# A macaron block on eight cores: the row vector as a plain transfer on SyncE's queue, and key tile 7's low probabilities on GpSimd

## What was changed

`rows` now comes as an array of 128 equal rows, made on the host, by a plain transfer on SyncE's queue, behind the gate and up weights and ahead of kvu. Before, ScalarE's queue sent it as a broadcast read of one row. VectorE makes the low part of tile 3 alone for groups 0 to 13, and GpSimd makes that of tile 7. Groups 14 and 15 stay as they were.

```diff
-DVE_LOWS = (3, 7)
+DVE_LOWS = (3,)
...
                 for i, (c0, c1) in enumerate(GU_PIECES):
                     sp.dma_start(gu_raw[:, :, c0:c1], gu_in[:, :, c0:c1]).then_inc(ld.gu[i], 16)
+                sp.dma_start(rows[:, :], rows_in).then_inc(ld.rows, 16)
                 sp.dma_start(kvu[:, :, :, :], kvu_in).then_inc(ld.kvu, 16)
...
                 act.dma_start(scales[:, :, :], scales_in).then_inc(ld.scale, 16)
-                act.dma_start(rows[:, :], rows_in.partition_broadcast(P)).then_inc(ld.rows, 16)
...
                     if n >= 2:
                         context_out(n - 2)
-                    probabilities(n - 1, 7)
+                    if by_vector(n - 1, 7):
+                        probabilities(n - 1, 7)
...
-        "rows": np.concatenate([np.asarray(L0_attn_ln_g), np.asarray(L0_attn_ln_b), np.asarray(L0_ffn_down_s)]),
+        "rows": np.repeat(np.concatenate([np.asarray(L0_attn_ln_g), np.asarray(L0_attn_ln_b), np.asarray(L0_ffn_down_s)])[None], P, axis=0),
```

## The computation

```python
def ffn(x):                       # 704 inner columns, ternary weights with scales
    g = x @ gate_w.T * gate_s
    u = x @ up_w.T * up_s
    return (silu(g) * u) @ down_w.T * down_s

def attention(x):                 # 16 heads of 128 + 64 (rope), latent of 64
    q_nope, q_pe = split(x @ q_w.T)
    kv_lat, k_pe = split(x @ kv_down_w.T)
    k_nope, v = split((layernorm(kv_lat) * ln_g + ln_b) @ kv_up_w.T)
    scores = concat(q_nope, rope(q_pe)) . concat(k_nope, rope(k_pe)) / sqrt(192)
    return (softmax(scores) @ v) @ out_w.T

x = x + 0.5 * ffn(layernorm(x))
x = x + attention(layernorm(x))
x = x + 0.5 * ffn(layernorm(x))
```

## Where the time went without the edit

| quantity | value |
|---|---|
| median of 3 runs | 354.27 us (352.82 to 358.49) |
| profiled execution, its own time | 353.62 us |
| its span, slowest core | 351.7 us |
| spans of the other cores | 347.4 to 350.3 us |
| TensorE busy | 326.9 us (93%) |
| VectorE busy | 274.4 us (78%) |
| ScalarE busy | 230.6 us (66%) |
| GpSimd busy | 204.2 us (58%) |
| mean granted TensorE clock, slowest core | 0.974 |

### Profiler output for the unedited kernel

How to read it: one execution, slowest core, us unless ns; L and a number is a source line. 1 busy time by engine, 2 the same in 40 slices (tenths; PEclk the granted TensorE clock), 3 DMA queues, 4 the chain that set the end, 5 groups by cost and what they waited for, 6 DMA issues and landing times.

```text
span 351.7 us, 5649 instructions; the slowest of 8 cores (347.4 to 351.7 us)
## 1 busy us (share of the span) xinstructions
PE 326.9 (93%) x1860; PEld 258.3 (73%) x1860; DVE 274.4 (78%) x439; ACT 230.6 (66%) x423; POOL 204.2 (58%) x192
## 2 busy tenths in 40 slices
PE   5869896999969999999999999999998999889996
PEld 5747685888737777877877877877677777668986
DVE  3397979468896989889899899899999886755632
ACT  2616632252448888878879879879877798766432
POOL 3326417366547887766676776766766675433513
PEclk9869999899989999999999999999999999999999
DMA  5999100000000000000000000000000000000000
GB/s 112 311 333 339 57 2 0 3 15 1 2 1 0 2 0 1 2 0 2 15 2 2 0 1 2 3 0 0 2 1 1 2 0 0 3 0 2 0 32 31
DMA packets 5340, 11.30 MB, mean 32 GB/s; under 512 B 640, under 2 KB 4288, under 8 KB 4672
## 3 DMA queue, kind: packets, MB, share of 16 engines
q1 hardware_dynamic: 4608, 10.36, 9.2%
q10 hardware_dynamic: 704, 0.60, 0.9%
HBM read 10.36 MB, written 0.52 MB: 31 GB/s over the span
## 4 chain that ended last, share of the span: by engine, by line
PE 69%; DVE 12%; issue 6%; POOL 5%; DMA 4%; ACT 2%; SPq 1%; DVEq 0%; POOLq 0%; ACTq 0%
PE s_pair L1570 19%; PE pre_bank L1520 8%; PE pair L1587 6%; PE pair L1497 6%; PE pair L579 4%; PE pair L1599 4%; DMA kvu<-in_kvu 4%; PE pre_bank L579 3%; PE bank L1633 2%; POOL odd_lows L833 2%; PE pre_bank L668 2%; PE bank L595 2%; PE s_pair L668 2%; DVE xn L449 2%; DVE mx L1315 2%
## 5 line engine op out<-in xcount | busy, mean ns | idle before, releaser
L1067 ACT ACTIVATE prob<-s_pair,raise_p 128x512 f32<-128x512 f32 x128 | 87.8, 686 | 34.1 <-PE s_pair L1570 28.8
L833 POOL TENSOR_TENSOR odd_lows<-prob,p_hi 128x512 f16<-128x512 f32 x46 | 62.7, 1376 | 33.8 <-ACT p_hi L1079 30.2
L833 POOL TENSOR_TENSOR even_lows<-prob,p_hi 128x512 f16<-128x512 f32 x46 | 62.0, 1361 | 33.2 <-ACT p_hi L1079 28.8
L1315 DVE TENSOR_REDUCE mx<-pre_bank 128x1 f32<-128x1024 f32 x58 | 70.8, 1220 | 12.7 <-PE pre_bank L1520 12.1
L1079 ACT ACTIVATE p_hi<-prob 128x512 fp32r<-128x512 f32 x120 | 75.3, 628 | 0.0
L1570 PE MATMUL s_pair<-q_hi,kst_lo 128*128 128x512 f32 x128 | 51.8, 405 | 0.4 <-issue 0.3
L1570 PE MATMUL s_pair<-q_hi,kst_hi 128*128 128x512 f32 x128 | 50.2, 392 | 0.0
L1570 PE MATMUL s_pair<-q_lo,kst_hi 128*128 128x512 f32 x128 | 50.0, 391 | 0.0
L1520 PE MATMUL pre_bank<-kst_hi,q_hi 128*128 128x512 f32 x116 | 38.5, 413 | 3.4 <-DVE mx L1315 3.2
L1587 PE MATMUL pair<-p_hi,vst 128*128 128x512 f32 x128 | 40.2, 395 | 1.0 <-DVE p_hi L1349 1.0
L1520 PEld LDWEIGHTS pre_bank<-kst_hi,q_hi 128*128 128x128 f32 x116 | 20.0, 190 | 15.2 <-issue 8.0
(11 more groups left out here) (243 smaller groups left out, 805.0 us busy)
## 6 DMA issues: line engine op xcount, KB each, us to landing
qn_raw<-in_qn SPq DMA_DIRECT2D x2, 1024.0 KB, 15.2
ow_raw<-in_ow SPq DMA_DIRECT2D x1, 2048.0 KB, 16.3
kvu<-in_kvu SPq DMA_DIRECT2D x1, 1024.0 KB, 13.5
qp_raw<-in_qp SPq DMA_DIRECT2D x1, 1024.0 KB, 11.4
dn_raw<-in_dn SPq DMA_DIRECT2D x1, 640.0 KB, 16.8
gu_raw<-in_gu SPq DMA_DIRECT2D x2, 256.0 KB, 7.9
gu_raw<-in_gu SPq DMA_DIRECT2D x1, 512.0 KB, 10.5
x<-in_x SPq DMA_DIRECT2D x1, 512.0 KB, 16.9
```

The costliest lines, as they stand in the source:

```text
L833: vec.tensor_tensor(p_lo[n % 2][:, kt, :], prob[:, kt % PROB_BUFS, :], f32(p_hi[:, kt % SPLIT_BUFS, :]), ALU.subtract).then_inc(done, 1)
L1067: nc.scalar.activation(prob[:, kt % PROB_BUFS, :], S_BANK[kt % 2], ACT.Exp, bias=raise_p[:, :], scale=SCALE).then_inc(at.e, 1)
L1315: nc.vector.reduce_max(mx[n % 2][:, b:b + 1], maxima_bank(n, b), AX).then_inc(at.mx, 1)
```

## Forecast, written ahead of the run

The prediction took TensorE to set the pace in attention, with VectorE's relief paying only in TensorE's waits. It took 1.1 and some 2 us of waits plus 0 for the row vector from 354.3, giving about 351.0 us, range 348.0 to 354.5.

## Timing with the edit

New time over old: 0.9918, so faster.

After the change the kernel takes 350.13 us (median of 8 runs) against 353.08 us before (8 runs, more than the three of the first table). The ratio is 0.9918 with a 95% interval of 0.9899 to 0.9937: faster by 2.2 to 3.6 us. The profiled execution took 350.87 us; its spans are 345.1 to 349.1 us on the eight cores.

What follows compares the result with a forecast made beforehand.

Steps and rivals of the forecast that it cites:

- Attention is bound by TensorE, so only its waits for VectorE can be won: Attention, 105 to 305 us: TensorE busy 98.91 and 96.21 of 100 us; relieving VectorE pays only in 3.2 and 1.1 us waits.
- GpSimd has room for tile 7: End of an attention group: GpSimd idles 1.26 us before the next group's first tile; taking tile 7 delays that by 0.1 us.
- The wait of 1.1 us for the low part of tile 7 goes: Attention: TensorE's one wait for odd_lows, key tile 7 of a group, was expected to vanish, worth 1.1 us.
- Some 2 of the 3.2 us of waits for a maximum go as well: Attention: of TensorE's four waits for a maximum from VectorE, 3.2 us together, some 2 us were expected to vanish.
- The prediction's slower case: Loads and attention: rows ahead lands kvu 0.6 to 1 us later, longer GpSimd operations cancel VectorE's relief; time 355.5 us.
- The first part counts 0, since the same bytes flow before kvu ends: Initial loads: moving the row vector's 192 KB ahead of kvu on its queue changes the time by 0, give or take 0.7 us.

## Afterwards

### Why the prediction came out right, and where it did not

The forecast was 351.0 us, 3.1 us less than before, and measured were 350.13 us and 2.9 us less. The main cause is that VectorE no longer makes tile 7: with that part alone the kernel took 351.53 us against 353.96 us, and attention got shorter by 1.9 us on every core. The second cause is that the row vector is no longer read as a broadcast: that part alone brought 352.67 us. The total came close, but two of its terms did not: attention was to gain 3.1 us and gained 1.9, and the row vector, counted 0, brought 1.7 us alone. The two errors have opposite signs, so the close total is luck. The range given, 348.0 to 354.5 us, would also have held the kernel before, at 353.08 us.

**Attention is bound by TensorE, so only its waits for VectorE can be won.** Right in the main. VectorE's busy time fell by 13.1 us (274.4 to 261.3) and attention by only 1.9 us. But not all of the 1.9 us came out of waits that the profile lists, as the table below shows.

**GpSimd has room for tile 7.** Right. Its own idle piece of 1.26 us ahead of each group's first tile took it, and the tile was done 2.4 us before TensorE used the group's low parts.

**The wait of 1.1 us for the low part of tile 7 goes.** Right, and it is the larger share of attention's gain. It stood ahead of the matmuls over the low parts of group 13: there VectorE came late, having waited 1.78 us for ScalarE's copy of the context first. Core 0 of the kernel before, as a timeline:

```profile
start us, us, engine line op out<-in xcount [idle before <-releaser]
...
298.60 0.42 DVE L1369 TENSOR_TENSOR cT_lo<-bank,cT_hi 128x256 fp32r<-128x256 f32 x1 [1.78 <-ACT cT_hi L1091]
298.94 1.26 DVE L833 TENSOR_TENSOR odd_lows<-prob,p_hi 128x512 f16<-128x512 f32 x1
...
300.35 1.05 PE L1599 MATMUL pair<-odd_lows,vst 128*64 128x512 f16 x8 [1.09 <-DVE odd_lows L833]
```

With tile 7 moved in group 13 alone the stretch fell by 1.2 us; with it moved in all groups but 13 the 1.1 us wait stayed.

**Some 2 of the 3.2 us of waits for a maximum go as well.** Wrong, this term was mis-sized: instead of 2 us, 0.3 us went, from 3.2 to 2.9 us. The time from one group's low-part matmuls to the next, in us, worked out from their starts on core 1; the last row is the kernel in which tile 7 moved in groups 0 to 12 alone:

```
group step            regular   9 to 10   10 to 11   11 to 12   12 to 13
before                 13.47     14.79      14.97      12.53      12.49
after                  13.40     13.41      14.76      13.87      11.32
moved in 0 to 12       13.40     13.41      14.74      13.87      12.49
```

The step from 9 to 10 lost a wait, and the step from 11 to 12 gained one of the same size: the three together are 42.3 us before and 42.0 us after. What is left is 0.07 us in each of eight regular groups (steps 1 to 2 up to 8 to 9), some 0.6 us in all; the profile lists no wait of TensorE in them, before or after, and where these 0.07 us come from stays open. With group 13 set apart, thirteen moved tiles are worth 0.8 us. The trace shows where the relief went. Core 1 before the change, as a timeline:

```profile
start us, us, engine line op out<-in xcount [idle before <-releaser]
...
268.43 0.72 DVE L449 TENSOR_SCALAR xn<-x,mv,rs 128x256 f32<-128x256 f32 x2
269.00 1.30 POOL L833 TENSOR_TENSOR even_lows<-prob,p_hi 128x512 f16<-128x512 f32 x1 [1.10 <-ACT p_hi L1079]
```

Core 1 after the change, VectorE with the wait that follows, and then GpSimd:

```profile
start us, us, engine line op out<-in xcount [idle before <-releaser]
...
265.11 2.68 DVE L449 TENSOR_SCALAR xn<-x,mv,rs 128x256 f32<-128x256 f32 x2
267.71 1.21 DVE L1315 TENSOR_REDUCE mx<-pre_bank 128x1 f32<-128x1024 f32 x1
...
268.98 0.73 PE L1521 MATMUL pre_bank<-kst_hi,q_hi 128*128 128x512 f32 x2 [1.06 <-DVE mx L1315]
```

```profile
start us, us, engine line op out<-in xcount [idle before <-releaser]
...
264.81 1.53 POOL L833 TENSOR_TENSOR odd_lows<-prob,p_hi 128x512 f16<-128x512 f32 x1 [0.17 <-ACT p_hi L1079]
266.31 1.34 POOL L833 TENSOR_TENSOR even_lows<-prob,p_hi 128x512 f16<-128x512 f32 x1
```

The two instructions that normalise x take 2.68 us here. Before the change the same two took 0.72 us on this core, most of it in a gap of 1.10 us in which GpSimd was idle. That gap is now filled by tile 7. The maximum behind them is late, and TensorE waits 1.06 us for it at 268.98 us; before, the wait of this step, 1.23 us at 268.05 us, stood ahead of the two instructions and not behind them. The longer times are there on every core: each of the two takes 1.38 to 1.39 us on all eight cores of the three kernels in which tile 7 moved in groups 0 to 12 or 0 to 13, and 0.40 to 0.41 us on all cores of the five others. The Trainium skill, "SBUF — State Buffer", section "Who interferes with whom", says that VectorE and GpSimd share a pair of ports by an exclusive lock held for a whole instruction, and that a `tensor_scalar` in a two-port mode can be blocked by it. The trace agrees: 2.68 us beside GpSimd's back-to-back pieces, 0.72 us without them.

The new wait in the step from 11 to 12, 1.23 us at 279.94 us on core 1, has the same look. Ahead of its maximum, VectorE's low part and its scaling of the context take 1.76 and 1.43 us beside GpSimd; in the same place before the change they took 0.68 and 0.59 us. The wait that went, 1.23 us at 253.09 us before, in the step from 9 to 10, had 1.81 and 1.37 us ahead of it. So moving the tile shifted where the two engines collide.

The prediction's slower case had VectorE's relief lost to longer operations of GpSimd, and the sum had no term for either engine. GpSimd's low parts grew little, from 1.36 and 1.38 us to 1.39 us in the mean; it is these operations of VectorE, ahead of the waits, that grew. That the normalisation takes longer when the tile moves is shown by the runs; that such longer operations, and not something else, keep the waits alive was read from the traces and not isolated by a run.

**The first part counts 0, since the same bytes flow before kvu ends.** Wrong. Alone it brought 1.7 us (1.1 to 2.3). Bytes were not the price, the form of the read was. As a plain transfer in its old place on ScalarE's queue it brought 1.3 us; as a broadcast in its new place on SyncE's queue it brought nothing (353.51 against 353.44 us). In all five profiles with the broadcast (the kernel before and four variants), four of the eight cores fall to under 120 GB/s in at least one stretch of 2 us between 6 and 12 us, and start scaling kvu at 17.4 us or later, the rest by 16.5 us. In the three profiles with the plain form no core falls under 159 GB/s there, and the latest start is 16.5 us. In the kernel before, the four slowed cores have a mean span of 350.3 us and the four others 348.2 us. The time is that of the slowest core, so a delay of 2 us on half of the cores can be nearly all in it. The prediction read the rows of one core, and that core was one of the slowed ones: its wait of 4.7 us for kvu looked like plain bandwidth. The spread between cores would have shown more.

**What does not add up.** The parts alone bring 2.6 and 1.7 us, together 2.9 us. The three intervals reach 0.6 to 0.8 us to either side, 1.2 us if combined as a root of squares, so the gap of 1.4 us is a little more than the runs allow. Plain medians give 2.4 and 1.3 us for the parts and 2.9 us together, a gap of 0.8 us, so the gap is not firm. Part of it may be real: once the late starts are gone, the slowest core is one whose clock fell. After the change the three cores with a granted clock of 0.94 between 20 and 50 us (4, 6 and 7) first use the low parts of even groups at 123.1 to 124.5 us, the five at 1.00 at 120.6 to 122.0 us. How much of the gap comes from that stays open.

### What to carry to other kernels

When an engine off the critical path is relieved, price each wait that it causes by itself: here one tile of fourteen held more than half of attention's gain (1.2 of 1.9 us), and of the waits in crowded groups one went and another of the same size came two groups on. Work that fills another engine's gap also takes that gap from whoever used it; look at what ran there before. When a forecast adds up terms, check each of them and not the total alone, as here two wrong ones cancelled. And a small vector needed in all partitions is not free because it is small: compare the DMA rate on every core while it loads, and try it as a ready-made array.

### What the runs showed of the hardware that was not expected

In this kernel a broadcast read of one row of 1.5 KB into 128 partitions slowed the other loads of half of the cores. For 192 KB issued early on ScalarE's queue, a slowed core moved 56 to 84 GB/s from 6 to 8 us and was back at 252 to 304 GB/s from 10 to 12 us; on core 5 of the kernel before, the DMA engines were 0.71 busy at the lowest rate. It did so on exactly one core of each neighbouring pair (0 or 1, 2 or 3, 4 or 5, 6 or 7), in all five profiles with it, not always the same one: cores 0, 2, 5 and 7 before, 1, 2, 5 and 6 with tile 7 alone. Why the pair splits was not tried. The Trainium skill, "DMA: Bandwidth & Descriptors", section "Queues, rings and completion order", says that each DMA engine goes round between queues a packet at a time. That fits the first gate and up piece being delayed by a slow transfer on the other queue on two of the slowed cores before: its rounding started at 11.49 us on core 5 and 11.39 us on core 7, at 7.56 and 7.48 us after. On the slowed cores 0 and 2 it started at 7.64 and 6.79 us, and no run here separates the two queues' share from slow reads of the pieces themselves.

Two instructions of VectorE that take 0.40 us each, `tensor_scalar` over 128x256 in float32, took 1.38 us each beside back-to-back pieces of GpSimd of 1.53 and 1.34 us.
